# u's silu in two bursts of four blocks, with the slots of in-projections, x-projection and one gate burst moved

## The diff under test

The silu of u is cut into two parts of four blocks; the first runs at slot -43, the second at -20 (before: one of eight blocks at -22). The halo addition, which only odd halves have, is cut alike. The x-projection goes from slots -20 and -19 to -18 and -17, its copy out from -16 to -15; its first four blocks wait only for the first silu. The first in-projections move from -79, -74, -69 to -78, -73, -68; the last gate silu from 45 to 37, and one gate transposition from 48 to 49.

```diff
-IN_SLOT = [-79, -74] + [GQ * j - 85 for j in range(2, E)]
+IN_SLOT = [-78, -73, -68] + [GQ * j - 85 for j in range(3, E)]
...
-HALO_SLOT, SILU_SLOT = [-24], [-22]
-XP_SLOT, LOW_SLOT = [-20, -20, -19, -19], [-16]
+HALO_SLOT, SILU_SLOT = [-45, -24], [-43, -20]
+XP_SLOT, LOW_SLOT = [-18, -18, -17, -17], [-15]
...
-SZ_SLOT = [5, 13, 29, 45]
-SZT_SLOT = [GQ * e + 9 for e in range(5)] + [43, 48, 65]
+SZ_SLOT = [5, 13, 29, 37]
+SZT_SLOT = [GQ * e + 9 for e in range(5)] + [43, 49, 65]
...
             def xproj(h, part, gates):
                 wait(pe, s_szs, gates)
-                if part == 0:
-                    wait(pe, s_u, n(h, 1, 0))
+                if part % 2 == 0:
+                    wait(pe, s_u, n(h - 1, 2, part // 2 + 1))
...
-            def silu_u(h):
-                wait(act, s_cv, n(h, HALO * E, HALO * E))
+            def silu_u(h, part):
+                wait(act, s_cv, n(h, HALO * E, HALO * E // 2 * (part + 1)))
                 if h % HB:
-                    wait(act, s_hal, (h // HB + 1) * HALO)
-                uu = u[h % 2][:].rearrange("p e t -> p (e t)")
+                    wait(act, s_hal, (h // HB * 2 + part + 1) * HALO)
+                uu = u[h % 2][:, part * (E // 2):(part + 1) * (E // 2), :].rearrange("p e t -> p (e t)")
                 nc.scalar.activation(uu, uu, ACT.Silu).then_inc(s_u, 1)
...
-            def add_halo(h):
-
-                wait(pool, s_cv, n(h, HALO * E, HALO * E))
+            def add_halo(h, part):
+
+                blocks = slice(part * (E // 2), (part + 1) * (E // 2))
+                done = (h // HB * 2 + part) * HALO
+                wait(pool, s_cv, n(h, HALO * E, HALO * E // 2 * (part + 1)))
                 for i in range(HALO):
-                    tap = cw[:, :, i:i + 1].broadcast_to([P, E, HALO - i])
-                    nc.gpsimd.tensor_tensor(halw[i][:], halo[:, :, i:HALO], tap, ALU.mult).then_inc(s_hw, 1)
+                    tap = cw[:, blocks, i:i + 1].broadcast_to([P, E // 2, HALO - i])
+                    nc.gpsimd.tensor_tensor(halw[i][:, blocks, :], halo[:, blocks, i:HALO], tap, ALU.mult).then_inc(s_hw, 1)
```

More of the change, by code:

```diff
@@ L935, in half @@
                         softplus(k, e)
-                    for _, k in silus:
-                        silu_u(k)
+                    for part, k in silus:
+                        silu_u(k, part)
                     for part, k in gates:
@@ L1253, in times_c @@
                 nc.gpsimd.tensor_tensor(st, st, cbc[:, QW * q:QW * (q + 1), :], ALU.mult).then_inc(s_hc, 1)
-            def add_halo(h):
-                wait(pool, s_cv, n(h, HALO * E, HALO * E))
+            def add_halo(h, part):
+                blocks = slice(part * (E // 2), (part + 1) * (E // 2))
+                done = (h // HB * 2 + part) * HALO
+                wait(pool, s_cv, n(h, HALO * E, HALO * E // 2 * (part + 1)))
                 for i in range(HALO):
-                    tap = cw[:, :, i:i + 1].broadcast_to([P, E, HALO - i])
-                    nc.gpsimd.tensor_tensor(halw[i][:], halo[:, :, i:HALO], tap, ALU.mult).then_inc(s_hw, 1)
+                    tap = cw[:, blocks, i:i + 1].broadcast_to([P, E // 2, HALO - i])
+                    nc.gpsimd.tensor_tensor(halw[i][:, blocks, :], halo[:, blocks, i:HALO], tap, ALU.mult).then_inc(s_hw, 1)
                 for i in range(HALO):
-                    pool.wait_ge(s_hw, h // HB * HALO + (i + 1))
+                    pool.wait_ge(s_hw, done + i + 1)
                     if i:
-                        pool.wait_ge(s_hal, h // HB * HALO + i)
-                    dst = u[h % 2][:, :, 0:HALO - i]
-                    nc.gpsimd.tensor_tensor(dst, dst, halw[i][:], ALU.add).then_inc(s_hal, 1)
+                        pool.wait_ge(s_hal, done + i)
+                    dst = u[h % 2][:, blocks, 0:HALO - i]
+                    nc.gpsimd.tensor_tensor(dst, dst, halw[i][:, blocks, :], ALU.add).then_inc(s_hal, 1)
             def rstd2(h, t):
@@ L1289, in half @@
                         ln1_rstd(slice(1, B), 2)
-                    for _, k in at(HALO_SLOT, g, h):
+                    for part, k in at(HALO_SLOT, g, h):
                         if k % HB:
-                            add_halo(k)
+                            add_halo(k, part)
             pool.wait_ge(s_c, 6)
```

## What the kernel has to compute

```python
x = einsum('bld,ed->bel', ctx, in_proj_w)
xc = causal_conv(x, conv_w)                    # 4 taps per channel
u = silu(xc + conv_b)                          # 1024 channels x 1024 steps, 4 sequences
dt_low, B, C = split(einsum('bdl,ed->bel', u, x_proj_w))
dt = softplus(dt_low @ dt_proj_w + dt_b)
state = state * exp(dt * A) + (dt * u) * B     # 16 states per channel, a scan over the steps
y = (sum(state * C) + D * u) * silu(layernorm(x))
x = x + tanh(g) * y
# then: layernorm, router, softmax, top-k of each expert, tokens @ expert_w, scatter-add
```

## Baseline

| | |
|---|---|
| median of 3 runs | 2208.98 us (2205.53 to 2209.02) |
| profiled execution | 2204.61 us, span 2202.8 us |
| busy in the span | DVE 1935.2 us (88%), POOL 1711.0 (78%), PE 1654.2 (75%), ACT 1414.0 (64%) |
| chain that ended last | POOL 23%, PE 22%, DVE 22%, issue 15%, ACT 12% |
| decays on ACT (L798) | 1024 of 688 ns |
| scans on DVE (L1006) | 1024 of 1.21 to 1.27 us |
| products with C on POOL (L1253) | 256 of 4536 ns |

### One profiled run, no edit

One profiled execution on the slowest core, in us unless ns is written; L12 is line 12 of the kernel. 1 busy time (PEld: TensorE's weight loads), 2 busy tenths in 40 slices (PEclk: granted clock), 3 DMA queues, 4 the chain that ended last, 5 costly groups with the idle time before them and its releaser, 6 DMA issues.

```text
span 2202.8 us, 23532 instructions
## 1 busy us (share of the span) xinstructions
PE 1654.2 (75%) x7564; PEld 1079.4 (49%) x7564; DVE 1935.2 (88%) x2082; ACT 1414.0 (64%) x2358; POOL 1711.0 (78%) x606
## 2 busy tenths in 40 slices
PE   7356666668888888888888888798887777799710
PEld 2235445555555555555554555455554555554300
DVE  7989899999999899979997999889988999930696
ACT  3456767776778777776887677867787777622000
POOL 0578899988899899988998999798989999930000
PEclk8677888889899999999899999898999898899865
DMA  9600232043735383436434553537442733376078
GB/s 366 237 25 14 80 132 104 30 144 112 278 124 174 98 296 125 166 108 239 159 116 158 198 212 116 168 126 263 130 142 86 287 128 131 96 252 229 0 314 352
DMA packets 144475, 358.69 MB, mean 163 GB/s; under 512 B 15842, under 2 KB 18402, under 8 KB 135138
## 3 DMA queue, kind: packets, MB, share of 16 engines
q1 hardware_dynamic: 140610, 343.57, 44.3%
q10 hardware_dynamic: 3744, 13.63, 1.5%
HBM read 310.48 MB, written 46.66 MB: 162 GB/s over the span
## 4 chain that ended last, share of the span: by engine, by line
POOL 23%; PE 22%; DVE 22%; issue 15%; ACT 12%; DMA 3%; ACTq 1%; DVEq 0%; POOLq 0%; SPq 0%
POOL states L1253 14%; DVE states L1006 13%; POOL states L1241 7%; PE pM L651 6%; PE pY L590 6%; ACT pDec L798 4%; PE pA L558 3%; DVE states L993 2%; DVE u L983 2%; PE pA L567 2%; ACT L771 1%; PE pD L632 1%; ACT L941 1%; PE pY L586 1%; POOL dtu L1232 1%
## 5 line engine op out<-in xcount | busy, mean ns | idle before, releaser
L1253 POOL TENSOR_TENSOR states<-states,cbc 128x2048 f32<-128x2048 f32 x256 | 1159.2, 4536 | 112.7 <-ACT carry L782 82.6
L798 ACT ACTIVATE pDec<-steps,an 128x512 f32<-128x512 f32 x1024 | 693.3, 688 | 408.6 <-DVE states L1006 406.3
L590 PE MATMUL pY<-con,states 128*128 128x128 f32 x4096 | 594.7, 308 | 195.1 <-POOL states L1253 195.0
L590 PEld LDWEIGHTS pY<-con,states 128*128 128x128 f32 x4096 | 549.6, 161 | 314.8 <-POOL states L1253 260.4
L1006 DVE TENSOR_TENSOR_SCAN states<-pDec,carry,states 128x512 f32<-128x512 f32 x512 | 628.0, 1271 | 47.2 <-ACT pDec L798 46.5
L1006 DVE TENSOR_TENSOR_SCAN states<-pDec,states 128x512 f32<-128x512 f32 x512 | 597.3, 1209 | 60.1 <-ACT pDec L798 59.7
L1241 POOL TENSOR_TENSOR states<-dtu,bbc 128x1024 f32<-128x1024 f32 x192 | 454.6, 2368 | 69.6 <-PE pY L590 56.5
L651 PE MATMUL pM<-wk,xfT 128*128 128x512 f32 x896 | 459.0, 628 | 3.2 <-ACT stg L865 2.7
L993 DVE TENSOR_TENSOR states<-pU,bbc 128x1024 f32<-128x1024 f32 x320 | 386.7, 1208 | 7.2 <-DMA bbc<-bc_scratch 4.4
L558 PE MATMUL pA<-ctx_sb,win 128*128 128x512 f32 x448 | 218.1, 632 | 46.4 <-issue 21.4
L651 PEld LDWEIGHTS pM<-wk,xfT 128*128 128x128 f32 x896 | 160.1, 204 | 105.7 <-issue 92.9
(11 more groups left out here) (175 smaller groups left out, 1402.5 us busy)
## 6 DMA issues: line engine op xcount, KB each, us to landing
wk<-in_expert_w SPq DMA_DIRECT2D x448, 256.0 KB, 4.1
bbc<-bc_scratch SPq DMA_DIRECT2D x32, 1024.0 KB, 6.9
cbc<-bc_scratch SPq DMA_DIRECT2D x32, 1024.0 KB, 8.9
sz<-in_x SPq DMA_DIRECT2D x34, 512.0 KB, 5.8
xt<-in_x SPq DMA_DIRECT2D x15, 1024.0 KB, 5.9
win<-in_winT SPq DMA_DIRECT2D x58, 256.0 KB, 2.6
x_scratch<-xt SPq DMA_DIRECT2D x14, 1024.0 KB, 6.6
xr<-x_scratch SPq DMA_DIRECT2D x28, 512.0 KB, 4.3
```

The lines of the kernel that those rows point to most:

```text
L590: mm = pe.matmul(pY[:, eT(t)], states[g % NST][:, i, eT(t)], ident, start=False, stop=(q == QG - 1 and i == QN - 1 and t == TT - 1), is_tr ...
L798: nc.scalar.activation(pDec[bank_of(h, k)][:], dt[e % 2], ACT.Exp, scale=an[:, k:k + 1]).then_inc(s_dec, 1)
L1253: nc.gpsimd.tensor_tensor(st, st, cbc[:, QW * q:QW * (q + 1), :], ALU.mult).then_inc(s_hc, 1)
```

## Timing with the edit

The kernel now needs 1.3% less time.

The changed kernel took 2178.38 us (median of 4, 2175.16 to 2181.15) beside 2207.26 us before: a ratio of 0.987, 95% interval 0.985 to 0.9891. It is faster by 28.9 us; the forecast was 2178.

A forecast was written before the change was run, and what follows sets the result against it. VectorE, held back by ScalarE's decays, sets the end. Per half 9.1 - 2.4 - 1.7 = 5 us saved, 35 over seven, taken as 31 for GpSimd waits: 2178 us, 8 times in 10 between 2160 and 2198.

The forecast's parts named there:

- Its first half: From about 200 to 1700 us VectorE's scans wait only for ScalarE's decays: 89.6 us in 57 waits, 12.8 per half.
- short bursts: At a half's end, two silu bursts of 4.37 us replace one of 6.18; VectorE's 5.08 us wait becomes 2.4.
- Banked decays: Before each half-burst, set apart from softplus and gate burst, decays can be banked; 1.2 us of wait counted for each.
- The second step: Some 20 us after the silu, x-projection behind the product's last matmuls leaves 1.7 of VectorE's 3.99 us wait per half.
- The gate burst: Moved to slot 37, it keeps three slots behind its load, as the one at slot 5, and costs nothing.
- the two waits that the prediction read: At a half's end VectorE loses 5.08 us behind the silu and 3.99 some 20 us later, 9.07 us together.
- 4 us off for GpSimd: GpSimd, busy 204.4 of 217 us per half, keeps some 8 us of room; waits on it cut 35 us to 31.

## Review

### Why the time was right and the reasons were not

The forecast of 2178 us met the measured 2178.38, a ratio of 0.987 (0.985 to 0.9891). Its first half, what bounds the kernel, held. VectorE scans without rest but for ScalarE's decays; its busy time stayed at 1934 us while its waits for decays between 200 and 1700 us fell from 89.6 to 52.4 us and 11.3 us of waits for sums came. What the gain was put down to did not hold, and the sum met the time by luck.

**The main cause.** The silu moved by two slots, from slot 42 of the half before to slot 44. There ScalarE issues it last, so that two short copies, of a gate (0.58 us) and of the router's logits (0.17 us), are now ahead of the silu and its two table loads (the burst, in which ScalarE writes no decay) instead of behind them. TensorE needs the logits copied before it may write their PSUM bank again, and runs in order: in one half it stood 6.33 us for them in the kernel before and 1.24 us in the changed one, and from 200 to 1700 us 30.7 and 8.2 us. Everything behind it, the product, the sums and the x-projection, came late by that, and so did ScalarE's copies of them and the decays behind those. With all moves of the change, the silu left whole and the copies ahead of it, the kernel took 2172.6 us; with the order of burst and copies turned round, and nothing else, 2201.0 us. These 28.4 us are as much as the whole change brought (28.9 us). They are measured with the silu in its new slot, where its own wait is short.

**The step that failed: short bursts.** The prediction took 2.7 us per half (5.08 less 2.4), 19 us over seven, from cutting the burst in two. The split alone, in the old place at the half's end, took 2205.4 us against 2208.4, ratio 0.9987: VectorE's waits right behind the silu fell from 40.0 to 37.8 us over the seven half ends, because each early burst has a wait of its own, 0.8 us under the scans of a sequence's second half and 2.4 us under those of a first half. All moves of the change with the silu left whole took 2172.6 us, 5.8 us less than the change itself (ratio 0.9838, 0.9823 to 0.9854, against 0.987, 0.985 to 0.9891: the intervals just touch), and those waits were 20 us. So the split does not carry the gain, and seems to cost a little.

The Trainium skill, ScalarE: Activation LUTs, section "Rules for kernel authors", advises to do all work of one table set before switching. These runs lean the same way, 2172.6 us with one burst and 2178.4 with two.

**Banked decays were a real effect, but brought little alone.** Decays are banked when ScalarE has written them into PSUM banks before the burst and VectorE has yet to scan them. The prediction counted on bursts set apart from the softplus to find such decays, and they do. With the silu whole at slot 44 VectorE still had scans and other work (a gating, an addition to x, two products) when the burst began, and waited 1.4 us behind it in one half, not 5.1 (at three of seven half ends still 4.3 to 5.1, where ScalarE had first stood for the gate's transposition). With the burst ahead of the copies this wait was short at all seven half ends, 10.1 us in all against 37.9 with the silu at slot 42, and the time was only 1.5 us lower (2201.0 against 2202.6 us). In one half VectorE's time came back as 2.2 us for sums and 5.57 us behind the late copy of the x-projection. A wait taken away at one place came back at the next that hung on TensorE.

**The second step: the x-projection.** The prediction said that the x-projection, held by the silu and a gate copy, kept the expert product back. The trace of the kernel before names another cause at six of seven half ends: TensorE stood for the copy of the logits, before product and x-projection both, and the x-projection then began without a wait. Only at the first half end, where no logits are due, did TensorE stand for the gate's copy (8.78 us). Moving the x-projection behind the product, with the in-projections and the gate transposition that hang on it and the silu left in its slot, took ScalarE's waits for the product from 33.6 to 2.1 us but raised those for the x-projection from 8.4 to 17.8 us, and brought 8 us (2200.0 against 2208.4, ratio 0.9967).

**The gate burst.** It was counted as free to move, which was right as to its load, but not as worth anything. Put back to slot 45 in the changed kernel it costs 6 us (2184.4 us; the intervals overlap); with the silu still at slot 42 its move brings nothing (2202.6 against 2200.0 us).

**Why the sum came out.** Several errors cancelled. Over seven halves the two waits that the prediction read were 63.0 us, and it left 28.7 of them: 16.8 behind the bursts and 11.9 at the product. The changed kernel has 18.3 us behind its bursts, close to the forecast though the split is not the reason; 15.5 us behind the copy of the x-projection; and 11.3 us for sums, a term that the prediction put at nothing. So its two waits gave 17.9 us and not 34.3. Another 8.0 us came from waits for decays that it had left as they were, and it had taken 4 us off for GpSimd, while no wait of VectorE from 200 to 1700 us names GpSimd in either trace. One move of the silu changed both what its own wait hangs on, the decays banked in its slot, and what the later waits hang on, when TensorE gets its copies; the prediction counted on the first and had no term for the second.

**Open.** Both copies moved together; the trace names the logits' copy at six half ends and the gate's at the first, and neither was tried alone. Whether two slots are needed, or whether a silu at slot 42 behind earlier copies does as well, was not tried, so what the copies' order is worth without the banked decays is not shown. Nor was the later silu with the x-projection in its old place.

### What to carry to other kernels

Before cutting a long burst on one engine, look at what stands behind it in that engine's queue: here a copy of 0.2 us that frees a bank for another engine was worth putting ahead of a 6 us burst. See also that the copy's own input is there by then: the gate's copy ahead of the burst held ScalarE up for 2.6 to 3.8 us in three halves of the changed kernel. When an engine that is not the named releaser of the bottleneck stands idle before the bottleneck's wait, follow its wait too; here the cause lay 20 us upstream. Read a wait at every repeat and not at one: the same burst cost 1.4 us in some halves and 5 in others. And test a change of several parts by putting parts back: here the part named first in the title was not the one that paid.

### What the runs showed of the hardware

TensorE's stand was dearer than its length. Granted clock and busy time of TensorE in the kernel before, behind its stand of 6.33 us, and in the changed kernel behind one of 1.24 us (the clock is the column behind the busy times, 0.50 in the first and 1.00 in the second fence):

```profile
core 0: us, PE busy (x), PEclk, DMA share, GB/s
...
953.00:958.00 5.00, 4.80 (x9) 0.50 0.14 48
```

```profile
core 0: us, PE busy (x) PEld busy (x) DVE busy (x) ACT busy (x) POOL busy (x), PEclk, DMA share, GB/s
...
941.80:945.00 3.20, 2.35 (x8) 1.07 (x8) 3.20 (x5) 3.17 (x3) 3.20 (x2) 1.00 0.94 277
```

After 6.33 us of standing the granted clock was 0.50, the 1.2 GHz level, and four matmuls of the product took 3.62 us; after 1.24 us it was 1.00, 2.4 GHz, and the same four took 1.88 us. With the transposition (1.09 against 0.63 us) and the first x-projection (4.19 against 3.65 us) that is 2.7 us more of delay. Behind a stand of 2.14 us elsewhere in the changed kernel the granted clock was 0.50 too (927.3 to 932.5 us): 16 matmuls of the sums took 3.67 us there, and 1.91 us in stretches at 1.00. The Trainium skill, TensorE: Matmul & The Clock Gate, section "Part 1: The HAM clock gate", states that an idle TensorE falls back to 1.2 GHz; the trace agrees, with 0.50 behind both of these stands.

Each table load took 1.28 us, and a whole burst of eight blocks from its first load to the next decay 6.23 us (943.34 to 949.57), which is 1.28 + 3.62 + 1.28 us and 0.05 more. The Trainium skill, ScalarE: Activation LUTs, section "What ACT_TABLE_LOAD costs", gives 1283 ns for the load, as here, and a drain of 1380 ns with it, of which nothing is seen in these bursts.
